# Cross attention on the row halves of TensorE's array, one head in each, with the projections kept on chip

**Profiler page.** How to read it: one execution, slowest core, us unless ns; L and a number is a source line. 1 busy time by engine, 2 the same in 40 slices (tenths; PEclk the granted TensorE clock), 3 DMA queues, 4 the chain that set the end, 5 groups by cost and what they waited for, 6 DMA issues and landing times. The chain is left out here.

```text
span 1487.3 us, 24352 instructions
## 1 busy us (share of the span) xinstructions
PE 1192.5 (80%) x9298; PEld 590.0 (40%) x9298; DVE 1011.8 (68%) x2048; ACT 729.4 (49%) x1466; POOL 513.6 (35%) x273
## 2 busy tenths in 40 slices
PE   5777899899898769689998989999998992475542
PEld 3422333333332357344444444444444431362332
DVE  6689788788784175567575757565756513987966
ACT  3146677777777622124444444444444552236664
POOL 8000000000000031046767676767676893610001
PEclk9779999999999976799999999999999996597877
DMA  3800020020000230520404040403122004500001
GB/s 103 183 23 1 2 47 2 2 47 2 1 2 1 90 152 17 151 56 14 122 13 122 13 122 14 111 24 91 44 73 62 2 23 137 195 1 1 1 0 57
DMA packets 36378, 78.86 MB, mean 53 GB/s; under 512 B 6241, under 2 KB 16514, under 8 KB 35878
## 3 DMA queue, kind: packets, MB, share of 16 engines
q1 hardware_dynamic: 36070, 77.03, 18.8%
q0 software_dynamic: 192, 0.27, 0.2%
HBM read 49.09 MB, written 28.18 MB: 52 GB/s over the span
## 5 line engine op out<-in xcount | busy, mean ns | idle before, releaser
L1111 POOL TENSOR_TENSOR total<-total,xprobs 128x1410 f32<-128x1410 f32 (+12 forms) x160 | 397.4, 2483 | 235.7 <-ACT xprobs L1159 231.0
L1159 ACT ACTIVATE xprobs<-psum 128x193 f32<-128x193 f32 (+5 forms) x560 | 222.6, 428 | 337.4 <-PE psum L1313 188.2
L494 ACT ACTIVATE probs<-psum 128x512 f32<-128x512 f32 (+3 forms) x640 | 296.8, 537 | 148.9 <-PE psum L610 83.6
L513 DVE TENSOR_REDUCE mx<-psum 128x2 f32<-128x1024 f32 (+3 forms) x320 | 324.0, 1060 | 55.8 <-PE psum L556 31.4
L1199 DVE CUSTOM_DVE_ANT_0 xjunk<-psum,contraction_rows 128x512 f16<-128x512 f32 (+3 forms) x448 | 239.4, 584 | 86.1 <-PE psum L1263 48.7
L1290 PE MATMUL psum<-xprobs,v_st 128*64 128x193 f32 (+5 forms) x1120 | 180.9, 438 | 7.6 <-ACT xprobs L1159 7.2
L605 PE MATMUL psum<-contraction_rows 64*128 64x512 f16 (+3 forms) x640 | 171.2, 355 | 17.3 <-ACT probs L494 13.4
L1258 PE MATMUL psum<-KHL,QHH 128*128 128x512 f16 (+3 forms) x448 | 146.5, 347 | 27.3 <-DMA KM<-xdense_qk 17.0
L556 PE MATMUL psum<-contraction_rows 64*128 64x512 f16 (+3 forms) x640 | 145.1, 365 | 27.9 <-DVE mx L513 24.1
L1308 PE MATMUL psum<-QHH,KHL 128*128 128x193 f16 (+5 forms) x560 | 164.9, 300 | 3.1 <-ACT xprobs L1159 2.4
L1309 PE MATMUL psum<-contraction_rows,KM 128*128 128x193 f16 (+5 forms) x560 | 163.7, 297 | 0.0
(11 more groups left out here) (183 smaller groups left out, 1687.2 us busy)
## 6 DMA issues: line engine op xcount, KB each, us to landing
xdense_qk<-xdense SPq DMA_DIRECT2D x32, 400.2 KB, 4.1
QHH<-xdense_qk SPq DMA_DIRECT2D x16, 400.2 KB, 7.1
KHL<-xdense_qk SPq DMA_DIRECT2D x16, 400.2 KB, 7.1
contraction_rows<-dense_qk SPq DMA_DIRECT2D x48, 128.0 KB
at<-att_x SPq DMA_DIRECT2D x3, 2048.0 KB, 8.7
att_x<-att SPq DMA_DIRECT2D x8, 448.0 KB, 2.5
contraction_rows<-xdense_qk SPq DMA_DIRECT2D x8, 400.2 KB, 10.3
KM<-xdense_qk SPq DMA_DIRECT2D x8, 400.2 KB, 11.5
```

Of the source, the lines that this page charges most:

```text
L494: nc.scalar.activation(probs[:, i % SETS, j, q0:], s_ps(n)[:, q0:], ACT.Exp, scale=1.0 / SELF_ONE).then_inc(exp_done, 1)
L513: nc.vector.tensor_reduce(mx[c][:, j:j + 2, t, i], pair(n)[:, :, 0:keys], AX, ALU.max).then_inc(aux_used, 1)
L1111: nc.gpsimd.tensor_tensor(total[0:rows, c, :, q0:n], total[0:rows, c, :, q0:n], probs[0:rows, i % SETS, :, q0:n], ALU.add).then_inc(sum_do ...
L1159: nc.scalar.activation(probs[0:rows, i % SETS, h, lo:hi], s_ps(n)[0:rows, 0:hi - lo], ACT.Exp, scale=1.0 / XONE).then_inc(exp_done, 1)
```

**Starting point.**

| what | value |
|---|---|
| time, median of 3 runs | 1490.33 us |
| time of the profiled execution | 1489.14 us |
| its span | 1487.3 us |
| TensorE busy, whole span | 1192.5 us (80%) |
| VectorE busy, whole span | 1011.8 us (68%) |
| ScalarE busy, whole span | 729.4 us (49%) |
| GpSimd busy, whole span | 513.6 us (35%) |
| window 900 to 1000 us (cross attention): TensorE, VectorE, ScalarE, GpSimd busy | 94.22, 68.59, 44.90, 67.03 us |
| the same window: granted TensorE clock | 1.00 |

**Task.**

```python
q, k, v = heads(x @ Wq), heads(cond @ Wk), heads(cond @ Wv)      # 16 heads of 64
dots = einsum('bhid,bhjd->bhij', q * 64 ** -0.5, k)
dots = where(mask, dots, neg);  dots = where(causal, neg, dots)
out = einsum('bhij,bhjd->bhid', softmax(dots), v)
x = layernorm(x + merge(out) @ Wo + bo)
```

**Change tried.** Each of the two heads of a pair lies on 64 partitions, as the projection leaves it. The trip of the projections through DRAM, which laid both heads' high and low parts over all 128 partitions, is gone; a ring of three buffers (`QK`) holds them. Where one full-height matmul served one head, matmuls of 64 rows now come in pairs, head 0 on the upper half of the array and head 1 on the lower. A score tile takes four such pairs (high-high, high-low, low-high, and the rows with shift and mask) where it took two full-height matmuls per head. A score pair takes two banks, and there are two such slots (four banks, before three single ones). All other work has two banks, before three; a maximum item serves both heads and takes both banks. The masks of the diagonal are those of the halves that self attention uses.

```diff
-        for h in range(2):
-            for i, (k0, keys) in enumerate(pieces(min(P * t + P, SX))):
-                out.append(("max", p, c, t, h, k0, keys, i))
+        for i, (k0, keys) in enumerate(pieces(min(P * t + P, SX))):
+            out.append(("max", p, c, t, k0, keys, i))
...
-                tiles += [((p, c, kt, h, lo, hi), hi - lo + OVERHEAD) for h in range(2) for lo, hi in segments]
+                tiles += [((p, c, kt, lo, hi), 2 * (hi - lo + OVERHEAD)) for lo, hi in segments]
...
+    head, after, tail, _ = interleave(tiles, items)
+
+
+    banks, at = {}, 0
+    for group in (head, *(after[key] for key, _ in tiles), tail):
+        for _, it in group:
+            banks[it] = at
+            at += 2 if it[0] == "max" else 1
+    placed = lambda group: [(banks[it], it) for _, it in group]
+    return tiles, (placed(head), {key: placed(x) for key, x in after.items()}, placed(tail), banks)
...
-    SRING, RING, SETS = 3, 3, 3
...
         s_ps = lambda n: m.psum[:, n % SRING, :]
-        o_ps = m.psum[:, 3:5, :].rearrange("p a b -> p (a b)")
-        aux = lambda n: m.psum[:, 5 + n % RING, :]
+        o_ps = m.psum[:, 4:6, :].rearrange("p a b -> p (a b)")
+        aux = lambda n: m.psum[:, 6 + n % RING, :]
...
-                def projections_out(p):
-                    sp.wait_ge(aux_used, number["k", p, np_ - 1] + 1)
...
-                        sp.dma_start(d.xdense[p % 2, part], dense[:, part, 0:SX]).then_inc(dense_out, 16)
...
-                    sp.wait_ge(dense_out, 64 * (p + 1))
...
-                    for tile, half, part in ((m.QHH, 0, 0), (m.KHL, 0, 2), (m.KHL, 1, 3), (m.QHH, 1, 0),
-                                             (m.QL, 0, 1), (m.KM, 0, 2)):
-                        sp.dma_start(tile[XD * half:XD * half + XD, p % 2, :, 0:SX],
-                                     d.xdense[p % 2, part].rearrange("(h d) q -> d h q", h=2)).then_inc(rows_in, 16)
...
-                    sp.dma_start(m.QL[XD:XD + 1, p % 2, :, q0:q0 + n],
-                                 rows.rearrange("(o h t) q -> o h (t q)", o=1, h=2)[:, :, 0:n]).then_inc(shift_in, 16)
-                    sp.wait_ge(shift_in, 16 * (2 * p + c + 1))
+                    for h in range(2):
+                        sp.dma_start(m.QR[XD * h:XD * h + 1, p % 2, q0:q0 + n],
+                                     rows.rearrange("(h t) q -> h (t q)", h=2)[h:h + 1, 0:n]).then_inc(shift_in, 16)
+                    sp.wait_ge(shift_in, 32 * (2 * p + c + 1))
...
                     q0, w = pieces(SX)[it[2]]
-                    if it[0] == "q" and it[2] == 0 and it[1]:
-                        act.wait_ge(dense_out, 64 * it[1])
                     act.wait_ge(aux_ready, n + 1)
-                    nc.scalar.activation(dense[:, i, q0:q0 + w], aux(n)[:, 0:w], ACT.Copy).then_inc(hi_done, 1)
+                    nc.scalar.activation(m.QK[:, it[1] % 3, i, q0:q0 + w], aux(n)[:, 0:w], ACT.Copy).then_inc(hi_done, 1)
 
...
-                        _, _, c, t, h, k0, keys, i = it
+                        _, _, c, t, k0, keys, i = it
                         rows = key_rows(t)
-                        nc.vector.tensor_tensor_reduce(
-                            out=junk[0:rows, n % RING, 0:keys], in0=bank[0:rows, 0:keys],
-                            in1=m.key_add[0:rows, k0:k0 + keys], scale=1.0, scalar=-3.0e38, op0=ALU.add,
-                            op1=ALU.max, accum_out=mx[c][0:rows, h, t - XC0 * c, i:i + 1]).then_inc(aux_used, 1)
+                        for h in range(2):
+                            if h:
+                                dve.wait_ge(aux_ready, n + 2)
+                            nc.vector.tensor_tensor_reduce(
+                                out=junk[0:rows, (n + h) % RING, 0:keys], in0=aux(n + h)[0:rows, 0:keys],
+                                in1=m.key_add[0:rows, k0:k0 + keys], scale=1.0, scalar=-3.0e38, op0=ALU.add,
+                                op1=ALU.max, accum_out=mx[c][0:rows, h, t - XC0 * c, i:i + 1]).then_inc(aux_used, 1)
...
                     bank, p = aux(n), it[1]
-                    side = p % 2
-                    if n >= RING:
-                        pe.wait_ge(aux_used, n - RING + 1)
+                    QK = m.QK[:, p % 3]
+                    last_bank = n + 1 if it[0] == "max" else n
+                    if last_bank >= RING:
+                        pe.wait_ge(aux_used, last_bank - RING + 1)
...
                     elif it[0] == "max":
-                        _, _, c, t, h, k0, keys, i = it
-                        if (c, t, h, i) == (0, 0, 0, 0):
...
+                        _, _, c, t, k0, keys, i = it
+                        if (c, t, i) == (0, 0, 0):
+                            pe.wait_ge(aux_used, number["k", p, np_ - 1] + 1)
                         rows = key_rows(t)
-                        last = nc.tensor.matmul(bank[0:rows, 0:keys], m.QHH[:, side, h, P * t:P * t + rows],
-                                                m.KHL[:, side, h, k0:k0 + keys], start=True, stop=True)
-                        if k0 + keys == min(P * t + P, SX):
-
+                        diagonal = k0 + keys == min(P * t + P, SX)
+                        for h in range(2):
+                            half = slice(XD * h, XD * h + XD)
+                            last = nc.tensor.matmul(aux(n + h)[0:rows, 0:keys], QK[half, 0, P * t:P * t + rows],
+                                                    QK[half, 2, k0:k0 + keys], start=True, stop=True)
+                            if not diagonal:
+                                last.then_inc(aux_ready, 1)
+                        if diagonal:
                             at = P * t - k0
-                            last = nc.tensor.matmul(bank[0:rows, at:at + rows], m.big_ident[:, 0:rows], m.tri_qk[:, 0:rows],
-                                                    start=False, stop=True, skip_group_check=True)
+                            for j, cut in enumerate((0, HALF)):
+                                for h in range(2):
+                                    half = slice(XD * h, XD * h + XD)
+                                    last = nc.tensor.matmul(aux(n + h)[0:rows, at + cut:at + rows], big_half[half, j, 0:rows],
+                                                            half_qk[half, j, cut:rows], start=False, stop=True,
+                                                            skip_group_check=True)
+                                    if j:
+                                        last.then_inc(aux_ready, 1)
+                        return
                     elif it[0] == "shift":
                         c = it[2]
                         pe.wait_ge(shift_ready, 2 * p + c + 1)
...
                 for n, it in head:
                     fill(n, it)
-                for n, (key, _) in enumerate(tiles):
...
+                for number_of_pair, (key, _) in enumerate(pairs):
+                    p, c, kt, lo, hi = key
+                    n, QK = 2 * number_of_pair, m.QK[:, p % 3]
+                    qa, rows = XQS[c][0], key_rows(kt)
                     q0 = max(0, P * kt - qa)
                     keys, cols = slice(P * kt, P * kt + rows), slice(qa + lo, qa + hi)
-                    out = s_ps(n)[0:rows, 0:hi - lo]
+                    diagonal = P * kt >= qa and lo == q0
                     if kt == 0:
-                        pe.wait_ge(shift_in, 16 * (2 * p + c + 1))
-                    if n >= SRING:
-                        pe.wait_ge(exp_done, n - SRING + 1)
-                    nc.tensor.matmul(out, m.KHL[:, par, h, keys], m.QHH[:, par, h, cols], start=True, stop=True)
-                    last = nc.tensor.matmul(out, m.KM[:, par, h, keys], m.QL[:, par, h, cols], start=False, stop=True,
-                                            skip_group_check=True)
-                    if P * kt >= qa and lo == q0:
-
-                        last = nc.tensor.matmul(out[:, 0:rows], m.big_ident[:, 0:rows], m.tri_kq[:, 0:rows],
-                                                start=False, stop=True, skip_group_check=True)
-                    last.then_inc(s_ready, 1)
+                        pe.wait_ge(shift_in, 32 * (2 * p + c + 1))
+                    if n + 1 >= SRING:
+                        pe.wait_ge(exp_done, n + 1 - SRING + 1)
+                    sides = [(QK[:, 2, keys], QK[:, 0, cols]), (QK[:, 2, keys], QK[:, 1, cols]),
+                             (QK[:, 3, keys], QK[:, 0, cols]), (m.KR[:, keys], m.QR[:, p % 2, cols])]
+                    for i, (k_side, q_side) in enumerate(sides):
+                        for h in range(2):
+                            half = slice(XD * h, XD * h + XD)
+                            last = nc.tensor.matmul(s_ps(n + h)[0:rows, 0:hi - lo], k_side[half], q_side[half],
+                                                    start=(i == 0), stop=True, skip_group_check=(i > 0))
+                            if i == 3 and not diagonal:
+                                last.then_inc(s_ready, 1)
```

(115 more changed lines are left out.)

1 line of the change is left out of this document (removed).

**Forecast.** The prediction took TensorE's nearly full in-order stream in cross attention, and whatever stops it, as the bound. Stops of 120 us less 38 us and 17 us saved gave +65 us: 1555 us, 8 chances in 10 for 1465 to 1610 us.

**After the run.** Slower: a run takes 9.5% more time than it did.

The changed kernel takes 1634.16 us (median of 4 runs, 1631.01 to 1642.88), the kernel before 1490.01 us beside it: a ratio of 1.095, 95% interval 1.0898 to 1.1001, or 144 us more. The profiled execution took 1631.01 us with a span of 1629.2 us (before 1487.3 us).

The account below looks back on a forecast made before the run.

Parts of the forecast that it names:

- The direction: Whole kernel: slower by 4%, with a chance of 0.70 for slower by over 1%.
- the main mechanism: Cross attention: a maximum item holds both remaining banks, so the next fill waits about 1.2 us for VectorE's two reads.
- new stops: Maximum fills in cross attention: 15 per head pair stop TensorE about 1.0 us each, plus shorter stops; 120 us added.
- saved streaming: Maximum matmuls in cross attention: paired on row halves, half of their 76 us of TensorE stream goes, 38 us saved.
- saved DMA wait: Projections in cross attention: TensorE's 17.0 us wait for the transfer back from DRAM goes.
- The way to the other side: Cross attention: score work mostly hides VectorE's reads, the 55 us come nearly whole, 1440 us; faster by over 1%: 0.22.

**Why the prediction was wrong.**

**The direction and the main mechanism were right, the size was not.** The forecast was 1555 us (1465 to 1610 us); the measured time is 1634.16 us. It was the sum of 120 us of new stops, 38 us of saved streaming and 17 us of a saved DMA wait, +65 us. The outcome is +144 us.

**Main cause.** All work other than scores has two PSUM banks where it had three, and a maximum item fills both, so TensorE cannot fill a maximum until VectorE has emptied both banks: the two engines take turns. Giving back only the third bank (with three banks for the scores where the change has four) brought 1634.16 to 1527.98 us; giving each maximum item one head and one bank again, and nothing else, brought 1557.57 us; both together 1507.62 us, so these two choices make 126.5 of the 144 us. The other way round, taking the third bank from the old kernel alone cost 75 us (1490 to 1565.13 us). The half-height matmuls are not the main cause: those of the scores are all still there, side by side, at 1507.62 us, and with one-head items in two banks the new kernel (1557.57 us) is no slower than the old one (1565.13 us).

The Trainium skill, page "TensorEngine Tiling (Array Packing)", section "Gotcha 1: PSUM Pressure", says that row tiling raises the pressure on PSUM and that different row tiles write to different banks. The trace agrees: a maximum item fills two banks where it filled one, and TensorE's idle time over the seven full head pairs is up from 39.9 to 157.5 us.

**New stops, forecast 120 us: somewhat too low, and near by luck.** TensorE's waits for VectorE over the seven full head pairs add up to 155 us (53.8 + 42.4 + 24.6 + 18.0 + 9.0 + 4.3 us and some small ones) against 20 us before, so 135 us are new. The forecast counted stops for maximum reads, at about 1.0 us each, the time of two reads being 1.2 us. Those came to 72 us: 89 stops (71.8 us) of 0.8 us in the mean. What made up for it had no term in the forecast. VectorE empties the bank of a projection in two passes of 0.69 us, and 29 maximum fills stopped behind them for 42.4 us, 1.5 us each; 15 more stopped behind values for 9.0 us; and the waits for the shift grew by 14 us (10.6 to 24.6 us). That the stops go with VectorE's work in the banks was tried by halving the maximum reads (and making the shift constant): 96.5 us less of VectorE's reads, 84 us less time, of which up to 17 us are the shorter wait for the shift.

**Saved DMA wait, forecast 17 us: right as a wait.** The wait for the projections to come back from DRAM (17.0 us before) is gone from the list of waits. What that alone brought in time was not tried.

**Saved streaming, forecast 38 us: the step that failed.** The forecast took 38 us off TensorE's stream and left the rest of the stream as long as it was. The maximum matmuls did get shorter (busy 146.5 to 84.0 us in the whole profile). But TensorE's busy time over the seven full head pairs rose by 24.4 us, from 499.1 to 523.5 us, where 38 us less were forecast. By this count 62 us of the 79 us by which the forecast missed lie here, 15 us in the stops. Where the ring has three banks the saving shows: TensorE is busy 477.5 us with two-head items and 499.9 us with one-head items, at clocks of 0.97 and 0.99. With two banks it is gone: 523.5 us with two-head items and 521.7 us with one-head items, at 0.92 and 0.99. The lower clock, below, can account for 49 us of the 62 us at most (an estimate). The stops themselves also show as busy time, since a matmul that stands alone counts longer than one in a row: taking a bank from the old kernel, with its matmuls as they were, raised its busy time from 499 to 532 us. How the 62 us divide between the two stays open, and so does what a shorter fill alone brings in time.

**What the forecast put at nothing: the clock.** The granted clock over the seven full head pairs fell from 0.99 to 0.92. The same value matmuls of 512 columns, before and after, in the window from 700 to 1100 us (busy us, mean ns):

```profile
L1290 PE MATMUL psum<-xprobs,v_st 128*64 128x512 f32 x192 | 51.3, 612 | 0.0
```

```profile
L1283 PE MATMUL psum<-xprobs,v_st 128*64 128x512 f32 x152 | 52.3, 772 | 0.0
```

Their mean went from 612 to 772 ns. Slices of 5 us of the profile after show one drop (columns: length, busy time of TensorE, weight load, VectorE, ScalarE, GpSimd; granted clock, DMA share, GB/s):

```profile
890.00:895.00 5.00, 2.00 (x9) 0.60 (x8) 2.98 (x5) 1.01 (x2) 0.77 (x1) 0.87 0.21 85
895.00:900.00 5.00, 5.00 (x30) 2.09 (x30) 2.31 (x7) 0.56 (x2) 0.80 (x1) 0.50 0.02 6
900.00:905.00 5.00, 5.00 (x38) 1.83 (x34) 2.94 (x10) 2.73 (x6) 3.90 (x2) 0.94 0.00 0
```

After a slice in which TensorE was busy 2.00 of 5 us, the next one ran wholly at half the clock (0.50, the 1.2 GHz level), and then most of one at 2.4 GHz. In slices of 1 us the clock leaves 2.4 GHz 29 times in the stretch after and twice before, behind stops of 3.0 us as here (891.46 to 894.47 us) and behind shorter ones that follow each other (1.51 and 0.60 us between 905 and 908 us). A mean of 0.92 between these two levels is 16% of 681 us, 109 us, at the lower one (0.99: 11 us). An upper estimate of the loss is half of that difference, 49 us of streaming, had TensorE streamed all that time; how much of it lies on the path was not separated. The clock goes with the stops: with nothing but VectorE's reads shortened (and the shift made constant), it rose from 0.92 to 0.95; over the eight kernels timed here it goes from 0.99 where TensorE idles 7% of the stretch to 0.92 where it idles 21 to 23%. With one more pair of matmuls ahead of each score pair, and the stops left in, it stayed at 0.92.

The Trainium skill, page "TensorE: Matmul & The Clock Gate", section "A second HAM failure mode: psum-queue depth-cycling", describes a kernel that cycles PSUM banks and idles briefly between groups of matmuls so often that its clock swings between the two levels. The trace agrees: 0.50 in one slice and 0.94 in the next, with no named stop above 3.1 us in that stretch.

**The way to the other side.** 1440 us was to come about if score work hid VectorE's reads. It does not: over the seven full head pairs 89 fills stopped for a maximum read, and 44 for a projection or values.

**What to carry to other kernels.**

Matmuls that run side by side on the row halves fill a bank each here, so a change that saves TensorE time may cut the depth of the ring that lets TensorE run ahead of the engine that empties it, here from three items to one; count how many items fit in the ring after the change, not how many banks. When a ring holds a single item, the two engines take turns, although each looks far from full, and it is the emptying that shows in the time: here 96.5 us less of VectorE's reads came with 84 us less time, while an estimated 36 us more of score matmuls in TensorE's stream came with 7 us more in the medians (16 us in the profiled executions). Price stops on TensorE with its clock, since the kernels whose TensorE stopped more also ran at a lower granted clock.

**What the runs showed of the hardware that was not expected.**

TensorE's busy time in the profile is not its work. The kernel before with one bank less has the same matmuls in the same order and a clock of 0.98 against 0.99, and shows 532 us busy in the stretch of the seven full head pairs, against 499 us (1.4% more instructions fall into its stretch, some 7 us). A 512-column matmul in a row starts 0.21 us after the one before, but counts 0.38 us when it stands alone, so a stream with more stops also shows more busy time.

The clock also fell without a long stop: over the seven full head pairs of the change no named stop was above 3.1 us, and at 907 us the clock left 2.4 GHz behind stops of 1.51 and 0.60 us.
